# Reordering GpSimd's work into sixteen pieces a sequence in an attention and mixture-of-experts layer

**Trace summary.** The page is one execution under the profiler, slowest core; times in us unless marked ns, Lnnn a source line. Parts: engine busy times, 40 slices in busy tenths (PEclk is TensorE's granted clock), DMA queues, the critical chain, the costliest instruction groups (busy, mean ns, idle before and its releaser), DMA issues. The chain is left out here.

```text
span 1215.1 us, 23260 instructions
## 1 busy us (share of the span) xinstructions
PE 1125.7 (93%) x7114; PEld 563.4 (46%) x7117; DVE 928.3 (76%) x1328; ACT 808.4 (67%) x1627; POOL 699.3 (58%) x1031
## 2 busy tenths in 40 slices
PE   4899999999999999999999998899999999999996
PEld 3222222222222222222222222269889989999952
DVE  6788999999999999999999999644545543443334
ACT  2278888888888888888888787754534434444636
POOL 4132565867867867866876856665545433333335
PEclk9999999999999999999999999999999999999998
DMA  5434344444344444444444354243334433321146
GB/s 162 145 86 119 110 113 125 119 126 130 120 127 124 127 123 119 126 128 115 129 126 121 120 143 147 86 106 82 87 74 100 89 78 78 78 65 40 42 164 260
DMA packets 170074, 138.43 MB, mean 114 GB/s; under 512 B 84563, under 2 KB 146647, under 8 KB 169952
## 3 DMA queue, kind: packets, MB, share of 16 engines
q1 hardware_dynamic: 160064, 117.22, 35.8%
q0 software_dynamic: 8688, 18.14, 4.5%
q10 hardware_dynamic: 1200, 1.57, 0.4%
HBM read 94.59 MB, written 42.19 MB: 113 GB/s over the span
## 5 line engine op out<-in xcount | busy, mean ns | idle before, releaser
L794 ACT ACTIVATE probs_sb<-ring_ps 128x512 f32<-128x512 f32 x1024 | 558.2, 597 | 132.7 <-PE ring_ps L607 122.3
L981 DVE TENSOR_REDUCE rowmax_sb<-mx_ps 128x4 f32<-128x2048 f32 x256 | 585.1, 2285 | 28.7 <-PE mx_ps L596 26.6
L607 PE MATMUL ring_ps<-region_sb 74*128 74x512 bf16 x1024 | 313.4, 388 | 1.8 <-ACT probs_sb L794 1.6
L619 PE MATMUL acc_ps<-probs_sb,values_sb 128*32 128x512 f32 x2048 | 273.9, 608 | 3.3 <-DVE TN_sb L990 3.3
L1549 POOL DMA_INDIRECT y_d<-probs_sb,values_sb x135 | 132.6, 982 | 198.4 <-DVE probs_sb L1278 171.8
L607 PEld LDWEIGHTS ring_ps<-region_sb 74*128 74x128 bf16 x1024 | 79.1, 97 | 314.3 <-ACT probs_sb L794 271.7
L897 ACT ACTIVATE xT_sb<-region_sb 128x512 f32 x78 | 49.1, 630 | 191.3 <-PE mx_ps L722 189.9
L1478 POOL DMA_INDIRECT rows_d<-sent_sb,pos_sb x128 | 127.0, 992 | 44.3 <-issue 39.7
L596 PE MATMUL mx_ps<-k_maxima_sb,q_maxima_sb 32*128 32x512 bf16 x1024 | 101.7, 387 | 49.4 <-DVE rowmax_sb L981 46.4
L1286 DVE TENSOR_TENSOR probs_sb<-mx_ps,probs_sb 128x1024 f32<-128x1024 f32 (+1 forms) x78 | 84.3, 1081 | 80.3 <-PE mx_ps L722 80.3
L738 PE MATMUL ring_ps<-region_sb,probs_sb 128*128 x1080 | 136.1, 278 | 3.7 <-DVE probs_sb L1286 2.3
(11 more groups left out here) (181 smaller groups left out, 1193.6 us busy)
## 6 DMA issues: line engine op xcount, KB each, us to landing
region_sb<-k_parts_d SPq DMA_DIRECT2D x64, 288.0 KB
region_sb<-q_parts_d SPq DMA_DIRECT2D x60, 288.0 KB
k_parts_d<-k_parts_sb SPq DMA_DIRECT2D x48, 256.0 KB
k_maxima_sb<-k_parts_d SPq DMA_DIRECT2D x256, 32.0 KB
probs_sb<-y_d SPq DMA_DIRECT2D x32, 256.0 KB, 5.3
q_maxima_sb<-q_parts_d SPq DMA_DIRECT2D x244, 32.0 KB
values_sb<-rows_d SPq DMA_DIRECT2D x57, 132.0 KB, 2.2
q_parts_d<-q_parts_sb SPq DMA_DIRECT2D x16, 384.0 KB, 2.9
```

The source lines that it names most:

```text
L607: nc.tensor.matmul(bank, KS[b % 2][0:KR + MR, h, P * c:P * (c + 1)], QS[b % 2][0:KR + MR, h, :], start=True, stop=True).then_inc(s_ring_re ...
L619: last = nc.tensor.matmul(acc_ps[VW * j:VW * (j + 1), 0, :], VE[b % 2][:, c, HG * g + j, :], PT[u % 2][:, j, c, :], start=(c == 0), stop=( ...
L794: nc.scalar.activation(PT[u % 2][:, i // QC, i % QC, :], ring_bank("st", u, i), ACT.Exp, scale=SCALE).then_inc(s_ring_done, 1)
L981: V.tensor_reduce(rowmax[u % 2][:, :].rearrange("p (j c) -> p j c", c=QC)[:, :, c], mx_ps[:, :, :], axis=AXX, op=ALU.max, negate=True).the ...
```

**Old kernel.**

- time, median of 3: 1229.27 us
- profiled execution, its own time: 1216.79 us
- its span: 1215.1 us
- TensorE busy: 1125.7 us (93%)
- VectorE busy: 928.3 us (76%)
- ScalarE busy: 808.4 us (67%)
- GpSimd busy: 699.3 us (58%)
- 313 to 526 us (attention), of 213 us: TensorE, VectorE, ScalarE, GpSimd busy: 201.05, 209.26, 177.76, 156.75 us
- 960 to 1100 us (experts), of 140 us: the same: 139.91, 62.30, 57.24, 51.70 us

**Reference program.**

```python
Q, K, V = heads(x @ Wq.T + bq), heads(x @ Wk.T + bk), heads(x @ Wv.T + bv)
probs = softmax(Q @ K.T / sqrt(8))
intervened = probs with key 0 set to 0, divided by its row sum
attn = (0.5 * probs + 0.5 * intervened) @ V
x = layernorm(x + attn @ Wo.T + bo)
logits = x @ gate_w.T                     # top two experts; weights by a softmax
weights, selected = phi_routing(logits)   # over the logits near to the maximum
out = sum over e of wte[:, e] * ((silu(x @ w1[e].T) * (x @ w3[e].T)) @ w2[e].T)
x = layernorm(x + out)
```

**Change tried.** GpSimd's program for a sequence is put into a new order of smaller pieces. The eight scatters, which stood in two groups of four, are issued singly between other work in quarters 0 to 2. Splitting of queries and keys is cut in two (`split_lead`, `split_rest`), the normalisation in three, the values in two. The layer norm's rows, `(ysum - mean) * rstd`, are made by ScalarE as `rstd * ysum + shift` in quarter 0 of the next sequence; GpSimd makes `shift` and, in quarter 1, the second copy of the rows and their destinations. SyncE stores the query parts one quarter earlier. On VectorE the statistics and moments are spread over three steps, and some routing steps move.

```diff
-        ROUTE = {..., (1, 4): range(10, 12),
-                 (2, 0): range(12, 15), (2, 4): range(15, 18), (3, 0): range(18, 20)}
+        ROUTE = {..., (1, 4): range(10, 13),
+                 (2, 0): range(13, 16), (2, 4): range(16, 19), (3, 0): range(19, 20)}
...
-                if g == 2:
+                if g == 1:
                     if is_seq(b + 2):
                         store_parts(b + 2, 0)
...
+            def normed_rows(b, c):
+                if c == 0:
+                    act.wait_ge(s_rstd, 4 * (b + 1))
+                nc.scalar.activation(XE[b % 2][:, c, 0, 0:D], ysum[:, c, :], ACT.Identity, scale=rstd[:, c:c + 1],
+                                     bias=shift[:, c:c + 1]).then_inc(s_sent_step, 1)
...
+                    if g == 0 and k % 2 == 1 and is_seq(b - 2):
+                        normed_rows(b - 2, k // 2)
...
                         elif (g, k) == (3, 2):
-                            ln_stats(b - 1, range(QC))
+                            ln_stats(b - 1, range(2, 4))
+                            ln_moments(b - 1, range(0, 1))
                         elif (g, k) == (3, 4):
-                            ln_moments(b - 1, range(QC))
+                            ln_moments(b - 1, range(1, 4))
...
+                    if (g, k) == (3, 0) and is_seq(b - 1):
+                        ln_stats(b - 1, range(0, 2))
...
             def inverse_deviation(b):
...
+                G.tensor_tensor(shift[:, :], meanvar[:, :, 0], rstd[:, :], ALU.mult).then_inc(s_rstd, 1)
+                pool.wait_ge(s_rstd, 4 * b + 3)
+                G.tensor_scalar(shift[:, :], shift[:, :], -1.0, None, ALU.mult).then_inc(s_rstd, 1)
...
-                for c in range(QC):
-                    G.tensor_scalar(first[:, c, :], ysum[:, c, :], meanvar[:, c, 0:1], rstd[:, c:c + 1],
-                                    ALU.subtract, ALU.mult).then_inc(s_sent_step, 1)
...
+                if g == 0:
+                    if is_seq(b + 2):
+                        split_lead(b + 2, 0)
+                    if is_unit(p + 1):
+                        split_negmax(p + 1)
+                    scatter_chunk(b - 3, 0)
+                    if is_seq(b + 2):
+                        split_rest(b + 2, 0)
+                    if is_seq(b + 2) and b + 2 > 0:
+                        split_lead(b + 2, 1)
+                    scatter_chunk(b - 3, 1)
+                elif g == 1:
+                    if is_seq(b - 2):
+                        finish_sent(b - 2)
+                    scatter_chunk(b - 3, 2)
+                    if is_unit(p + 1):
+                        split_negmax(p + 1)
                     if is_seq(b - 1):
+                        product_of_sums(b - 1)
+                    scatter_chunk(b - 3, 3)
+                    if is_seq(b - 1):
+                        normalise_second(b - 1)
+                    if is_seq(b - 1):
+                        normalise_first(b - 1)
+                    scatter_chunk(b - 3, 4)
+                elif g == 2:
+                    if is_seq(b - 1):
+                        normalised_sum(b - 1)
+                    scatter_chunk(b - 3, 5)
+                    if is_unit(p + 1):
+                        split_negmax(p + 1)
                     if is_seq(b - 2):
                         count_rows(b - 2)
                     if is_seq(b + 2) and b + 2 > 0:
+                        split_rest(b + 2, 1)
+                    scatter_chunk(b - 3, 6)
                     if is_seq(b - 1):
                         add_bo(b - 1)
+                    scatter_chunk(b - 3, 7)
+                else:
                     if is_seq(b - 1):
                         residual(b - 1)
+                    if is_unit(p + 1):
+                        split_negmax(p + 1)
+                    if is_seq(b + 1):
+                        values_with_bias(b + 1)
                     if is_seq(b + 1):
                         values_without_key0(b + 1)
                     if is_seq(b - 1):
+                        inverse_deviation(b - 1)
```

More of the change, by code:

```diff
@@ L125, in layer @@
         meanvar = sb("meanvar", [P, QC, 2])
-        minushalf, rstd = (sb(n, [P, QC]) for n in ("minushalf", "rstd"))
+        minushalf, rstd, shift = (sb(n, [P, QC]) for n in ("minushalf", "rstd", "shift"))
         LL = sb("logits", [P, 2, QC, E])
@@ L279, in layer @@
         ONCE = {(-2 * NG, 4): ("gc", 0), (-2 * NG + 1, 0): ("gw", 0)}
-        ROUTE = {(0, 0): range(0, 3), (0, 2): range(3, 6), (0, 4): range(6, 9), (1, 0): range(9, 10), (1, 4): range(10, 12),
-                 (2, 0): range(12, 15), (2, 4): range(15, 18), (3, 0): range(18, 20)}
+        ROUTE = {(0, 0): range(0, 3), (0, 2): range(3, 6), (0, 4): range(6, 9), (1, 0): range(9, 10), (1, 4): range(10, 13),
+                 (2, 0): range(13, 16), (2, 4): range(16, 19), (3, 0): range(19, 20)}
         ring_at, ring_count = {}, 0
@@ L482, in _ @@
                         store_parts(0, 1)
-                    if 2 < b + 3 < NB:
-                        load_xT(b + 3)
+                if g == 2 and 2 < b + 3 < NB:
+                    load_xT(b + 3)
                 if g == 3 and 0 < b + 2 < NB:
@@ L921, in _ @@
                     magnitudes(NB - 2 if t == 0 else NB - 1)
+                if t in (2, 16):
+                    for c in range(QC):
+                        normed_rows(NB - 2 if t == 2 else NB - 1, c)
                 if t in (1, 13):
@@ L1016, in ln_moments @@
                 if b > 0:
-                    dve.wait_ge(s_sent_step, SENT_STEPS * (b - 1) + QC)
+                    dve.wait_ge(s_rstd, 4 * b)
                 for c in chunks:
@@ L1348, in split_negmax, with split_lead @@
                                 ALU.subtract).then_inc(s_m_split, 1)
-            def split_qk(b, which):
+            def split_lead(b, which):
                 n = split_no(b, which)
@@ L1359, in split_qk, with split_rest @@
                 G.tensor_tensor(exact[:, :], exact[:, :], parts[:, 0, :], ALU.subtract).then_inc(s_split_step, 1)
+            def split_rest(b, which):
+                n = split_no(b, which)
+                exact, parts = full[which], qk_parts[which]
                 pool.wait_ge(s_split_step, 3 * n + 2)
@@ L1363, in split_qk, with values_with_bias @@
                 G.tensor_tensor(parts[:, 2, :], exact[:, :], parts[:, 1, :], ALU.subtract).then_inc(s_split, 1)
-            def values_without_key0(b):
+            def values_with_bias(b):
                 VEb = VE[b % 2]
@@ L1372, in values_without_key0 @@
                                            .to_broadcast([P, QC, NH, DK]), ALU.add).then_inc(s_v_step, 1)
+            def values_without_key0(b):
+                VEb = VE[b % 2]
                 pool.wait_ge(s_v_step, 3 * b + 1)
@@ L1380, in _, with by_head, per_head @@
             product, second, inverse2 = (recips[:, n, :] for n in range(3))
+            def by_head(t):
+                return t[:, :, :, :].rearrange("p g c d -> p (g c) d")
+            def per_head(n):
+                return recips[:, n, :].unsqueeze(2).to_broadcast([P, NG * L // VW, DK])
             def product_of_sums(b):
@@ L1385, in product_of_sums, with normalise_second @@
                 G.tensor_tensor(product, second, z, ALU.mult).then_inc(s_norm, 1)
[L1387 to L1393, removed]
+            def normalise_second(b):
                 pool.wait_ge(s_norm, NORM * b + 3)
@@ L1399, in normalise, with normalise_first, normalised_sum @@
                 G.tensor_tensor(by_head(T2), SUMS[:, :, DK:2 * DK], per_head(2), ALU.mult).then_inc(s_norm, 1)
+            def normalise_first(b):
                 pool.wait_ge(s_norm, NORM * b + 6)
                 G.tensor_tensor(by_head(T1), SUMS[:, :, 0:DK], per_head(0), ALU.mult).then_inc(s_norm, 1)
+            def normalised_sum(b):
                 pool.wait_ge(s_norm, NORM * b + 7)
@@ L1427, in inverse_deviation @@
                 pool.wait_ge(s_ln, LN * (b + 1))
+                if b > 0:
+                    pool.wait_ge(s_sent_step, SENT_STEPS * (b - 1) + QC)
+                if b >= 2:
+                    pool.wait_ge(s_scattered, SPARE + SENT * (b - 1))
                 G.tensor_scalar(rstd[:, :], meanvar[:, :, 1], EPS, 4.0, ALU.add, ALU.mult).then_inc(s_rstd, 1)
-                pool.wait_ge(s_rstd, 2 * b + 1)
+                pool.wait_ge(s_rstd, 4 * b + 1)
                 pool.wait_ge(s_pre, 2 * b + 1)
@@ L1434, in inverse_deviation @@
                 G.tensor_tensor(rstd[:, :], rstd[:, :], minushalf[:, :], ALU.pow).then_inc(s_rstd, 1)
-                pool.wait_ge(s_rstd, 2 * b + 2)
+                pool.wait_ge(s_rstd, 4 * b + 2)
                 pool.wait_ge(s_pre, 2 * b + 2)
@@ L1441, in inverse_deviation, with finish_sent @@
                                 rstd[:, :].unsqueeze(2).to_broadcast([P, QC, E]), ALU.mult).then_inc(s_logits, 1)
[L1443 to L1447, removed]
+                G.tensor_tensor(shift[:, :], meanvar[:, :, 0], rstd[:, :], ALU.mult).then_inc(s_rstd, 1)
```

(39 more changed lines are left out.)

**Outcome.** Slower: a run takes 0.79% more time than it did.

The changed kernel takes 1237.0 us (median of 14 runs, 1234.43 to 1240.57), the kernel before 1228.31 us on the same chip (14 runs, 1222.11 to 1234.39): a ratio of 1.0079, 95% interval 1.0058 to 1.0100. It is slower by 0.8%, and no run of it was faster than the slowest run of before.

A forecast was written before the change was run, and what follows sets the result against it. The prediction took a ring of TensorE and VectorE to bound the attention part. From 1229.3 us it took 5.5 us for gaps and 4 us for the hand-over: about 1220 us, range 1209 to 1230.

The forecast's parts named there:

- the ring of TensorE and VectorE: Attention part: TensorE may not refill the four score-maximum banks before VectorE's 2.28 us reduction ends; it waits 46.4 us in all.
- GpSimd and ScalarE are not at their limit: Attention part: taking 64 row normalisations from GpSimd pays nothing by itself, only through VectorE's gaps or the hand-over.
- The gaps themselves: Between VectorE's reductions: spreading work saves some 0.6 us a sequence, net about 0.4 us, times 14 sequences: 5 to 6 us.
- The hand-over: Attention to expert part: first tile's rows, 7.1 us late for VectorE, come earlier as scatters move forward; 4 us counted.
- The expert part stays as it is: The tail after the hand-over is otherwise TensorE's and stays; no saving counted.
- The strongest way to the other side: GpSimd's small pieces, behind 1 us transfers, reach VectorE late: 0.8 us in each of 15 sequences, about 1234 us; slower: 0.14.

**Why the prediction was wrong.**

The forecast was 1220 us, faster by 9 us: 5.5 us from shorter gaps between VectorE's reductions and 4 us from an earlier hand-over to the expert tiles. The kernel became slower, 1237.0 us against 1228.31 us (ratio 1.0079, 1.0058 to 1.0100).

**The main cause.** GpSimd's new order puts 128x512 operations beside two of VectorE's small operations with two inputs in SBUF, in every steady sequence, and VectorE stands still until they end: the operation that makes the places went from 359 to 1199 ns, the update of the logits from 191 to 1088 ns, of the same shapes. TensorE waits for the reduction behind them, and a sequence takes 47.80 instead of 46.13 us. Between the same two transposes, eleven sequences apart (212.36 and 720.27 us before, 216.35 and 743.02 us after), the changed trace lost 18.8 us: 14.9 us in nine sequences, 1.65 us each, 3.8 us in one in which TensorE's clock fell behind the long update, and 0.1 us in the last. Two exchanges of neighbours in GpSimd's order, with no work changed, bring the two operations back to 233 and 191 ns, the sequence to 46.07 us and the kernel to 1217.45 us beside 1221.28 us for the kernel before (ratio 0.9959, 0.9936 to 0.9981). The kernel before with one useless GpSimd addition, in time that GpSimd had free, lost 8.6 us (1228.51 against 1219.95 us), and VectorE's comparison ended with that addition.

The Trainium skill, SBUF — State Buffer, section "Who interferes with whom", says that a VectorE instruction with two SBUF inputs contends with a GpSimd instruction that reads SBUF. The traces agree for the operations here: the 1.20 us operations end within 0.1 us of GpSimd's, while VectorE's reduction, whose input is in PSUM, kept 2.29 us throughout. They do not agree for every GpSimd operation: beside the four 128x128 row normalisations of the kernel before (420.77 to 423.96 us), two of VectorE's operations with two inputs in SBUF, at 423.19 and 423.41 us, took 0.19 and 0.25 us.

**That the attention part is held by the ring of TensorE and VectorE** was right: the reduction stayed at 2.29 us, and TensorE's wait for it went from 46.4 to 65.4 us over the whole execution.

**"GpSimd and ScalarE are not at their limit", so only VectorE's own gaps and the hand-over count.** This step failed. GpSimd's load did not matter, but what it runs at the moment of a gap did. The trace of before showed it already: the second comparison of a sequence took 0.75 us and the product 0.66 us, each ending with a GpSimd operation (440.68 and 440.63 us, 457.99 and 457.91 us), while the first comparison of the sequence, alone, took 0.19 us, and the update beside an indirect transfer 0.19 us. VectorE and GpSimd before:

```profile
425.99 0.19 DVE L1060 TENSOR_TENSOR H_sb<-absl_sb,rank_sb 128x32 f32<-128x32 f32 x1
426.21 0.19 DVE L1063 SCALAR_TENSOR_TENSOR logits_sb<-H_sb,logits_sb 128x32 f32<-128x32 f32 x1
```

```profile
426.17 1.12 POOL L1478 DMA_INDIRECT rows_d<-sent_sb,pos_sb  x1 [0.30 <-DVE H_sb L1060]
...
439.56 1.07 POOL L1401 TENSOR_TENSOR T_sb<-TN_sb,recips_sb 128x512 f32<-128x512 f32 x1
...
456.65 1.26 POOL L1370 TENSOR_TENSOR values_sb<-values_sb,bv_sb 128x512 f32<-128x512 f32 x1
```

The forecast took the 0.75 and 0.66 us for what the operations cost, and never laid GpSimd's new order beside VectorE's gaps. The product did get shorter (660 to 226 ns), but the update and the places, which met little or nothing before, now met 1.15 and 1.28 us of GpSimd.

**The gaps themselves.** A saving of 0.6 us a sequence was expected from spreading statistics, moments and the product over three gaps, against 0.2 us for one more operation elsewhere. With the meetings removed, the three intervals between reductions measure 2.80 + 2.89 + 2.77 = 8.46 us, against 3.04 + 2.98 + 2.93 = 8.95 us before: 0.49 us saved. The gap with one more operation grew by 0.14 us (3.10 to 3.24), and another by 0.25 us (2.79 to 3.04) from a remaining meeting with a cast. So the two terms of the forecast, together 0.4 us a sequence, were about right (0.49 - 0.14 = 0.35 us); the remaining meeting, which it did not count, takes most of that back, and a sequence stands at 46.07 against 46.13 us.

**The hand-over.** 4 us were counted because the first tile's rows came 7.1 us late to VectorE. They now come 1.2 us late, and nothing was gained: TensorE had the last unit of attention to finish in either kernel, and its first tile matmul starts after a wait of 1.75 us for ScalarE's copy of the weights in both traces. In the profiled execution the tile starts 26.0 us later (818.4 against 792.4), against 22.7 us lost up to the last steady transposes: the hand-over cost some 3 us more, and TensorE ran at a granted clock of 0.51 for 16 us of it (0.79 in 16 us of before).

**The expert part stays as it is:** roughly. In the traces it takes 419.0 instead of 422.7 us from the first tile matmul to the end; this was not pursued.

**The strongest way to the other side** was named as small pieces that reach VectorE late, 0.8 us in each of 15 sequences, with 1234 us (12 us on top of 1220 make 1232). The time was near, the mechanism was not: the reciprocals wait once for 0.8 us, as before. Nor does moving the rows to ScalarE cost: with the rows back on GpSimd the kernel took 1244.46 us, 1.8% above before.

**What stays open.** The clock. Between 100 and 740 us TensorE's granted clock fell to 0.50, the 1.2 GHz level, twice in the changed kernel and never in the kernel before. Both times TensorE had just waited for VectorE's reduction, 1.42 and 1.51 us, behind an operation that GpSimd held. The second was the long update; the first was a product of 1.30 us (0.22 us elsewhere) in the first sequence with routing. GpSimd, VectorE and TensorE after:

```profile
164.09 1.33 POOL L1432 TENSOR_TENSOR attn_sb<-T_sb 128x512 f32<-128x512 f32 x1
```

```profile
164.20 1.30 DVE L1081 TENSOR_TENSOR factor_sb<-magnitudes_sb,top_sb 128x64 f32<-128x64 f32 x1
```

```profile
167.76 0.39 PE L596 MATMUL mx_ps<-k_maxima_sb,q_maxima_sb 32*128 32x512 bf16 x4 [1.42 <-DVE rowmax_sb L993]
```

The same holds for all 18 falls in the traces of the seven kernels other than before: each stands right behind such a wait, of 1.33 to 1.66 us, and 14 of them behind the long update. The four kernels with the long update have eleven such waits each and two to six falls; the three without it have one wait each and 0, 1 and 1 falls; in the kernel before no such wait is above 0.6 us. So the long update brings the long waits, but which of them a fall follows is not shown: in the changed kernel nine of the eleven had none behind them, and with both operations made short the one wait that was left (1.42 us) had none either. With GpSimd's addition of bo put behind a scatter, so that the places alone were short, the clock fell six times and the kernel took 1238.18 us; with the other scatter put ahead of the query split, so that the update alone was short, it fell once and the kernel took 1224.69 us.

Open too is the size: 14 sequences at 1.67 us would make about 23 us by estimate, where the medians differ by 8.7 us. The kernel before took 1228.31 us in that comparison, and 1221.28 and 1219.95 us in the two beside the experiments; beside the 1221.28 us, kernels that keep both meetings took 1244.46 us (the rows back on GpSimd) and 1239.94 us (VectorE's steps at their old places), 23.2 and 18.7 us above it. There the runs of before differ with the granted clock: the three shortest of 13 (1218.19 to 1219.12 us) had 0.988 to 0.990 over the whole execution, the three longest (1226.42 to 1228.74 us) 0.974 to 0.984. For its runs in the first comparison no clock is at hand, so it stays open whether the clock made them longer.

**What to carry to other kernels.**

Before moving work on GpSimd, lay its timeline beside VectorE's and look at every VectorE operation with two SBUF inputs that stands on a critical ring: what counts is which GpSimd operation runs at that moment, not how busy GpSimd is. An operation whose mean duration changes between places of one trace, with the same shape, is the sign (0.19 and 0.75 us here), and a standstill is shown as busy time, so neither busy shares nor lists of waits tell of it. In this kernel, 128x512 additions and casts held such operations, while the update of the logits beside an indirect transfer took its 0.19 us; moving a transfer into the place of an addition was enough.

**What the runs showed of the hardware that was not expected.**

- A cast holds VectorE's two-input operation as an addition does: 0.48 us instead of 0.19 us, ending with the cast (430.98 and 430.94 us). An indirect transfer of GpSimd, from 427.51 us for 0.97 us, did not hold the update at 427.67 us (0.19 us). It does not hold for every meeting: with the rows back on GpSimd, an operation beside an indirect transfer that the rows followed directly took 0.43 us.
- The row normalisation of 128x128 on GpSimd took 806 ns as subtract and multiply with the means and deviations, and 446 ns as multiply and add with the deviations and shifts; ScalarE takes 483 ns for it.
- The same two operations can meet with either outcome: VectorE's sum of the two comparisons began at 440.71 us in the kernel before, together with GpSimd's 128x512 addition, and took 0.19 us; in the kernel with one more addition the same two began together at 584.60 us, and the sum took 1.32 us and ended with the addition. What decides between them is not shown.
- A loss of under 1 us a sequence can be followed by falls of TensorE's clock that cost more than itself: in nine sequences, taking the long update away brought 20.65 us, of which 0.95 us a sequence makes 8.6 us and 12.1 us went with six falls.
